# Filter matmuls for two heads at once on 64 columns, half of the time slices during the solve, query projections among the joins

## The chip, the cores and the metric

One Trainium2 chip, eight cores. The batch has four sequences of 512 tokens; a core makes half of one, 256 tokens of its own (and reads the 256 before them), with no exchange between cores. The metric is the device time of one execution in microseconds (us), that of the slowest core; lower is better.

## The reference, cut to what matters

One layer: a gated delta-rule attention with convolution paths, then cross attention to 1,601 context tokens, then a SiLU feed-forward part; a layer norm behind each. All is float32. What the change touches is in the first part, for 256 channels in 4 heads of 64:

```
q, k, v = silu(dwconv(hs @ Wq, 4 taps)), the same with Wk and Wv
u, w    = T @ (v * beta), T @ (k * beta),  T = inv(I - attn) for each chunk
paths   = [dwconv(v, 3 taps), dwconv(v, 15 taps), dwconv(v, 64 taps), delta rule, v]
o       = sum over paths of probs * path;   probs come from statistics of the paths
```

"The filters" below are the three long convolutions of v (3, 15 and 64 taps, each channel with its own taps). "The solve" is the inverse T of blocks of 16, and "the joins" are the products that put blocks of 16 together to 32 and 64.

## The kernel before, in words

It is one hand-ordered program: each engine has its list of instructions, and semaphores tie the lists. No planner chooses an order; what stands first in an engine's list runs first.

**Until the solve.** TensorE (PE) projects keys and values (`project(0)` to `project(3)`; `project(4)` and `project(5)` are the queries), VectorE adds the four taps of the short convolutions, except for the values' second half, whose taps are matmuls with diagonal weights (L737). VectorE then solves all blocks of 16 at once (L1262 to L1271), some 30 small operations one after the other. In that time PE makes the key products (L708), the convolution of L738, the two query projections (L687) and turns the keys (L748, `k_turned`; ScalarE keeps them, L496).

**The joins.** `m1` (L824), `m2` (L832), `m1n` (L844) and `m2n` (L853) are four groups of many small matmuls; each waits for VectorE or ScalarE to keep the group before. Between them PE has fillers: the time slices, the turned values, and `sum_statistics` (L811), which adds up weight rows that GpSimd has summed from five 2 MB loads of gW1 (L405).

**The time slices** (`windows`, L771). For the filters every channel needs overlapping windows of 80 tokens, a window for each 8 outputs. A slice w is four transposes of 80 tokens by 128 channels into one PSUM bank (`WIN_BANK[w % 2]`, banks 5 and 3), and ScalarE moves it to `win` (`keep_win`, L486). There are 16 slices: 8 for each half (ct) of the channels. Slice w waits until slice w - 2 is kept. Two are made ahead of `m1`, six between the joins, and eight in a row after `m2n`.

**The filters** (`filters`, L794). For a channel the matmul has the windows as weights (80 rows, 32 columns: 32 windows of 8 outputs) and the taps as moving data (80 rows, 24 columns: 3 filters at 8 shifts). So one matmul is one channel, 256 in all, and the four heads go to the four quarters of the PSUM partitions. Sixteen channels of each head fill a bank (`FCH = 16`, four groups u), and an eviction of 128 x 384 moves a group to `fir` (ScalarE for even u, L539; VectorE for odd u, L1389). PE takes them in eight units of half a group, 32 matmuls each. Between the units stand the local products (L880), the query norms (L867) and `states_within` (L898), in the order

```
filters(1) local_products(0) query_norms() filters(1) local_products(1)
for t in (0, 2, 3, 1): filters(1) states_within(t)
filters(2)   then the transitions (L924) and the chain of states (L932, L947, L977)
```

When all four groups are kept, eight DMAs (`send_fir`, four each on SP's and ScalarE's queues) spread `fir` over the paths; VectorE sums them for the statistics (L1356, L1362), which PE needs at L1033, behind the fillers of L676.

**Queues.** SP loads gW1 for p = 2 after `m2` (L348), p = 3 and 4 after GpSimd's sums, then comes its `send_fir`, then the later weights. GpSimd scales the turned keys (L425) ahead of its sums 2 to 4.

## Time and profile before

| | us |
|---|---|
| time, median of 3 runs | 174.87 (173.63 to 177.19) |
| the profiled execution | 176.95 |
| its span, the slowest core (core 2) | 175.2 |
| spans of the other cores | 167.2 to 172.4 |
| core 2: first joining product (L824) | 32.45 |
| core 2: first filter matmul (L794) | 53.88 |
| core 2: first transition (L924) | 76.70 |
| core 2: PE busy | 154.3 of 175.2 |

The profile records one execution; its page shows the slowest core, and the trace holds all eight. Times inside it count from the first instruction. PE is TensorE's matmuls, PEld its weight loads, DVE VectorE, ACT ScalarE, POOL GpSimd, SP the queue that issues most DMAs. L794 is line 794 of the kernel. A float32 matmul leaves two records of each kind, a transpose one. "Issue" in a chain of waits is time in which an engine stands still and waits for nothing that the profile shows. PEclk is the granted TensorE clock, 1.00 being 2.4 GHz and 0.50 being 1.2 GHz.

### The profile page before, as it was taken

How to read it: one execution, taken by the hardware profiler on the slowest of the kernel's cores; microseconds unless marked ns; L12 is line 12 of the kernel's file. 1: busy time of each engine (PE TensorE's matmuls, PEld its weight loads, DVE VectorE, ACT ScalarE, POOL GpSimd, SP SyncE). 2: the span in 40 equal slices, each digit the busy share in tenths (PEclk: the TensorE clock that was granted, in tenths of full speed). 3: DMA queues.
4: the chain of work that ended last, by engine and by line, in shares of the span. 5: the costliest groups of instructions: out<-in, count | busy, mean ns of one | idle time of the engine just before them, and what ended most of it. 6: DMA issues, size and time to landing. Idle time of an engine off the chain costs nothing.

```text
span 175.2 us, 4558 instructions; the slowest of 8 cores (167.2 to 175.2 us)
## 1 busy us (share of the span) xinstructions
PE 154.3 (88%) x2010; PEld 123.1 (70%) x2010; DVE 81.3 (46%) x208; ACT 68.7 (39%) x129; POOL 53.7 (31%) x51
## 2 busy tenths in 40 slices
PE   7799998799987982999998999858869999999990
PEld 5349646687856872999776799543445799999980
DVE  1059788873484502024588055482172505034333
ACT  3037115662589810200303685112057394144430
POOL 5051999950069995980030000000020000000000
PEclk9999579855999655555799999975999999999998
DMA  5899999408994292007998999100000000000001
GB/s 78 237 332 324 330 239 183 104 4 273 269 277 157 60 337 90 4 6 178 244 270 231 291 380 343 48 0 0 0 7 0 0 0 0 4 0 0 4 0 60
DMA packets 9986, 23.49 MB, mean 134 GB/s; under 512 B 1549, under 2 KB 7758, under 8 KB 9166
## 3 DMA queue, kind: packets, MB, share of 16 engines
q1 hardware_dynamic: 8574, 22.01, 43.4%
q10 hardware_dynamic: 1392, 1.18, 2.5%
q8 instruction: 16, 0.26, 0.6%
q14 instruction: 4, 0.03, 0.1%
HBM read 22.14 MB, written 0.26 MB: 128 GB/s over the span
## 4 chain that ended last, share of the span: by engine, by line
PE 74%; DVE 10%; ACT 5%; issue 5%; DMA 4%; SPq 0%; DVEq 0%
PE psum L1132 7%; PE psum L1110 7%; PE psum L1183 6%; PE psum L898 5%; PE psum L794 5%; DMA arena<-in_xT_dram 4%; PE psum L771 4%; PE psum L811 4%; PE psum L1191 3%; PE psum L676 3%; PE psum L687 3%; PE psum L995 2%; PE psum L1055 2%; DVE psum L1271 2%; PE psum L1100 2%
## 5 line engine op out<-in xcount | busy, mean ns | idle before, releaser
L405 POOL TENSOR_TENSOR arena<-arena 128x512 f32<-128x512 f32 x35 | 43.9, 1279 | 19.0 <-DMA arena<-in_gW_dram 18.1
L449 ACT ACT_TABLE_LOAD x12 | 15.4, 1283 | 2.5 <-issue 2.3
L1110 PE MATMUL psum<-arena 128*128 128x512 f32 (+1 forms) x32 | 13.9, 582 | 1.4 <-ACT arena L600 1.4
L676 PE MATMUL psum<-arena 128*128 128x256 f32 x42 | 12.6, 455 | 1.2 <-DVE arena L1197 1.2
L436 POOL TENSOR_TENSOR arena<-arena 128x512 f32<-128x512 f32 x1 | 1.3, 1267 | 38.6 <-PE psum L1092 38.6
L794 PE MATMUL psum<-arena 80*32 80x24 f32 x512 | 8.4, 220 | 5.0 <-issue 4.3
L687 PE MATMUL psum<-arena 128*128 128x512 f32 (+1 forms) x24 | 11.5, 618 | 1.2 <-DMA arena<-in_xT_dram 1.2
L1132 PE MATMUL psum<-arena 128*128 128x128 f32 (+1 forms) x104 | 12.2, 276 | 0.0
L1132 PEld LDWEIGHTS psum<-arena 128*128 128x128 f32 (+1 forms) x104 | 11.8, 192 | 0.3 <-ACT arena L632 0.3
L794 PEld LDWEIGHTS psum<-arena 80*32 80x32 f32 x512 | 7.3, 144 | 6.6 <-issue 5.5
L1110 PEld LDWEIGHTS psum<-arena 128*128 128x128 f32 x32 | 6.3, 216 | 7.9 <-issue 6.0
L771 PE MATMUL psum<-arena 128*80 128x128 f32 x64 | 10.4, 314 | 1.4 <-ACT arena L496 0.7
L676 PEld LDWEIGHTS psum<-arena 128*128 128x128 f32 x42 | 9.4, 230 | 2.8 <-DVE arena L1197 1.2
L486 ACT ACTIVATE arena<-psum 80x512 f32<-80x512 f32 x16 | 9.1, 601 | 5.6 <-PE psum L771 5.6
L1183 PE MATMUL psum<-arena 128*128 128x128 f32 x96 | 11.0, 275 | 0.0
L1183 PEld LDWEIGHTS psum<-arena 128*128 128x128 f32 x96 | 11.0, 192 | 0.1
L1213 DVE SCALAR_TENSOR_TENSOR arena<-psum,arena 128x511 f32<-128x511 f32 (+2 forms) x9 | 6.6, 747 | 7.9 <-ACT arena L453 7.7
L771 PEld LDWEIGHTS psum<-arena 128*80 128x80 f32 x64 | 7.6, 135 | 3.2 <-ACT arena L486 1.4
L687 PEld LDWEIGHTS psum<-arena 128*128 128x128 f32 x24 | 5.0, 220 | 6.1 <-issue 3.9
L898 PE MATMUL psum<-arena 128*128 128x128 f32 x32 | 8.3, 441 | 0.0
L1384 DVE COPY arena<-psum 128x512 f32<-128x512 f32 x2 | 1.4, 692 | 14.3 <-PE psum L898 14.3
L898 PEld LDWEIGHTS psum<-arena 128*128 128x128 f32 x32 | 7.1, 328 | 0.2
(201 smaller groups left out, 269.2 us busy)
## 6 DMA issues: line engine op xcount, KB each, us to landing
arena<-in_gW_dram SPq DMA_DIRECT2D x5, 2048.0 KB, 14.1
arena<-in_taps_dram SPq DMA_DIRECT2D x2, 960.0 KB, 28.2
arena<-in_ctxT_dram SPq DMA_DIRECT2D x1, 1601.0 KB, 14.4
arena<-in_ctx_dram SPq DMA_DIRECT2D x1, 1536.0 KB
arena<-in_wgT_dram SPq DMA_DIRECT2D x1, 768.0 KB, 15.9
arena<-in_wuT_dram SPq DMA_DIRECT2D x1, 768.0 KB, 17.1
arena<-in_wdT_dram SPq DMA_DIRECT2D x1, 768.0 KB, 18.5
arena<-in_xT_dram SPq DMA_DIRECT2D x2, 256.0 KB, 6.2
```

The lines of the kernel that those rows point to most:

```text
L405: pool.tensor_tensor(y, x, sl(w1_raw, 0, P, r0 + (n + i) * HF, (1, HF)), ALU.add).then_inc(w1_add, 1)
L449: act.activation(scratch[:, i:i + 1], scratch[:, 0:1], function)
L486: act.activation(sl(win, 0, WIN, ct * P * BLK + b * WPB, (BLK, P), (1, WPB)), bank(WIN_BANK[w % 2], 0, WIN, 0, (1, P), (P, WPB)), ACT.Copy ...
L676: pe.matmul(bank(into, 0, P, 0, (1, 2 * P)), warm[:, 0:P], warm, start=True, stop=True, skip_group_check=True)
L687: last = pe.matmul(bank(PROJ_BANK[n], 0, P, 0, (1, size + before)), sl(w_in, 0, P, k * 3 * D + proj * D + ct * P, (1, P)), sl(xT, 0, P, k ...
L771: last = pe.transpose(bank(WIN_BANK[w % 2], 0, WIN, i * P, (1, P)), sl(vT, 0, P, ct * W + first, (1, WIN)), ident)
L794: last = pe.matmul(bank(FIR_BANK[u], BLK * h, BLK, j * FB * NF, (1, FB * NF)), sl(win, 0, WIN, c * BLK, (1, BLK)), sl(taps, 0, WIN, c * FB ...
L811: last = pe.matmul(bank(W1S_BANK, 0, P, half * D, (1, D)), sl(expand, 0, P, p * P, (1, P)), sl(w1_part, 0, P, p * HF + half * D, (1, D)), ...
L898: last = pe.matmul(bank(4 + t, 0, P, h * 2 * DV, (1, 2 * DV)), sl(u_all, 0, P, (t * H + h) * P, (1, P)), sl(vk, 0, P, uw_of(t, h, 0), (1, ...
L1110: last = pe.matmul(bank(4 * t + c, 0, P, 0, (1, w)), sl(qk, 0, P, k * Q + t * P, (1, P)), sl(ctx_t, 0, P, k * S_CTX + off, (1, w)), start= ...
L1132: last = pe.matmul(bank(2 * t, 0, P, m * P, (1, P)), sl(ctx_n, 0, kv, g * D + m * P, (1, P)), sl(pT, 0, kv, g * Q + t * P, (1, P)), start= ...
L1183: last = pe.matmul(bank(FFN_BANK[n], 0, P, i * P, (1, P)), sl(w, 0, P, k * HID + m * P, (1, P)), sl(x2T, 0, P, k * Q + t * P, (1, P)), sta ...
```

## The change

- A filter matmul takes the windows of two heads as 64 weight columns and the taps of the same two heads as 48 moving columns. There are 128 of them. Each fills 64 partitions with 2 x 2 head combinations; of these only the two of a head with itself are used. A bank holds 8 channels of each head (`FCH = 8`): eight groups of 16 matmuls, eight evictions of 128 x 384, four on each engine. `fir` doubles and gets room of its own behind `w_in`, and `send_fir` picks each head's half.
- Banks for the groups: `FIR_BANK = (3, 0, 2, 3, 0, 2, 3, 2)`; each group from the fourth on waits until the last group in its bank is kept.
- Slices 0 to 7 (the first half of the channels) are made during the solve, in banks 4 and 5: two ahead of the values' convolution, six behind it. Slices 8 and 9 stand after `m1n`, 10 and 11 between the two statistics' sums after `m2n`, 12 to 15 behind them.
- The keys are turned after `m1` (banks 0 and 3), `project(4)` follows, and `project(5)` stands after the first turned values. ScalarE loads its Sqrt and Silu tables before it keeps the keys, and the Silu of the queries comes between slices 11 and 12.
- VectorE: `conv_q(4)` moves behind the transpose, `conv_q(5)` behind the copy of `m1n`, and the four `place` copies behind the copy of `m2n`, ahead of the scaled values.

```diff
--- before.py
+++ after.py
...
-FCH = 16
+FCH = 8
 FGROUPS = DV // FCH
...
-        fir = w_in
+        fir = new(2 * FB * NF * DV, B)
+        top[0] = B + 2 * FB * NF * DV
         a32 = new(TH * C2)
...
                 queue.dma_start(sl(paths, 0, P, t * PT + h * PH, (1, NF * DV)),
-                                sl(fir, BLK * h + n * t, n, 0, (NF * DV, FB), (1, NF * DV))).then_inc(fir_sent, 16)
+                                sl(fir, BLK * h + n * t, n, h % 2 * NF * DV, (2 * NF * DV, FB), (1, NF * DV))).then_inc(fir_sent, 16)
...
-        FIR_BANK, WIN_BANK = (3, 0, 2, 3), (5, 3)
+        FIR_BANK = (3, 0, 2, 3, 0, 2, 3, 2)
+        WIN_BANK = NWIN // CT // 2 * (4, 5) + NWIN // CT // 2 * (5, 3)
+        K_BANK = (0, 3)
...
-            return (bank(FIR_BANK[u], 0, P, 0, (1, FB), (FB, NF), (FB * NF, FCH)),
-                    sl(fir, 0, P, u * FCH, (NF * DV, FB), (DV, NF), (1, FCH)))
+            return (bank(FIR_BANK[u], 0, P, 0, (1, FB), (FB, 2 * NF), (2 * FB * NF, FCH)),
+                    sl(fir, 0, P, u * FCH, (2 * NF * DV, FB), (DV, 2 * NF), (1, FCH)))
...
                 act.wait_ge(win_mm, w + 1)
-                act.activation(sl(win, 0, WIN, ct * P * BLK + b * WPB, (BLK, P), (1, WPB)),
-                               bank(WIN_BANK[w % 2], 0, WIN, 0, (1, P), (P, WPB)), ACT.Copy).then_inc(win_kept, 1)
+                act.activation(sl(win, 0, WIN, ct * P * BLK + b * WPB, (BLK, 2), (2 * BLK, DV), (1, WPB)),
+                               bank(WIN_BANK[w], 0, WIN, 0, (DV, 2), (1, DV), (P, WPB)), ACT.Copy).then_inc(win_kept, 1)
+            keep_win(0)
+            keep_win(1)
             act.wait_ge(v_conv_mm, 1)
             act.activation(conv_dst(3), bank(PROJ_BANK[3], 0, P, 0, (1, W)), ACT.Silu).then_inc(silu_done, 1)
-            for n in (4, 5):
-                act.wait_ge(projected, n + 1)
-                act.activation(conv_y(n), q_src(n, 0), ACT.Copy, scale=conv_w(n, CONV_K - 1)).then_inc(q_tap, 1)
-            for i in range(2):
-                act.wait_ge(k_turned, i + 1)
-                act.activation(k_tok[:, i * 2 * D:(i + 1) * 2 * D], bank(4 + i, 0, P, 0, (1, 2 * D)), ACT.Copy).then_inc(k_kept, 1)
+            for w in range(2, NWIN // CT):
+                keep_win(w)
             load_table(ACT.Sqrt)
...
             act.activation(rn, r2, ACT.Sqrt).then_inc(rooted, 1)
-            for w in range(4):
-                keep_win(w)
             load_table(ACT.Silu)
-            keep_win(4)
-            keep_win(5)
+            for i in range(2):
+                act.wait_ge(k_turned, i + 1)
+                act.activation(k_tok[:, i * 2 * D:(i + 1) * 2 * D], bank(K_BANK[i], 0, P, 0, (1, 2 * D)), ACT.Copy).then_inc(k_kept, 1)
+            def first_tap(n):
+                act.wait_ge(projected, n + 1)
+                act.activation(conv_y(n), q_src(n, 0), ACT.Copy, scale=conv_w(n, CONV_K - 1)).then_inc(q_tap, 1)
+            first_tap(4)
+            first_tap(5)
...
                            ).then_inc(m1n_kept, 1)
-            keep_win(6)
-            act.wait_ge(q_conv, 2)
-            act.activation(qT, y_q, ACT.Silu).then_inc(q_silu, 1)
-            keep_win(7)
+            keep_win(8)
+            keep_win(9)
             act.wait_ge(made, ZEROS_SET)
...
                            ).then_inc(u_all_ready, 1)
-            for w in range(8, NWIN):
+            keep_win(10)
+            keep_win(11)
+            act.wait_ge(q_conv, 2)
+            act.activation(qT, y_q, ACT.Silu).then_inc(q_silu, 1)
+            for w in range(12, NWIN):
                 keep_win(w)
...
             act.activation(rq, r2q, ACT.Sqrt).then_inc(rq_rooted, 1)
+            keep_fir(2)
             keep_uw(3)
-            keep_fir(2)
+            keep_fir(4)
+            keep_fir(6)
             act.wait_ge(fir_act, FGROUPS // 2)
...
             key_norms(1).then_inc(ss_mm, 1)
+            done_win = [0]
+            def windows(count):
+                for w in range(done_win[0], done_win[0] + count):
+                    ct, b = divmod(w, NWIN // CT)
+                    if w == 0:
+                        pe.wait_ge(a_ready, 2)
+                    if w == NWIN // CT + 1:
+                        pe.wait_ge(k_kept, 2)
+                    if w >= 2:
+                        pe.wait_ge(win_kept, w - 1)
+                    if b == 0:
+                        pe.wait_ge(silu_done, 3 + ct)
+                    for i in range(WPB):
+                        first = OWN + FB * (b * WPB + i + 1) - WIN
+                        last = pe.transpose(bank(WIN_BANK[w], 0, WIN, i * P, (1, P)), sl(vT, 0, P, ct * W + first, (1, WIN)), ident)
+                    last.then_inc(win_mm, 1)
+                done_win[0] += count
             project(3)
...
+            windows(2)
             pe.wait_ge(made, DIAGS)
...
             last.then_inc(v_conv_mm, 1)
-            project(4)
-            project(5)
+            windows(NWIN // CT - done_win[0])
...
-            pe.wait_ge(a_ready, 2)
-            turn(kT, (0, 1), 4, k_turned)
-            turn(kT, (2, 3), 5, k_turned)
-            done_win = [0]
-            def windows(count):
-                for w in range(done_win[0], done_win[0] + count):
-                    ct, b = divmod(w, NWIN // CT)
-                    if w == 0:
-                        pe.wait_ge(k_kept, 2)
-                    if w == 1:
-                        pe.wait_ge(silu_done, 4)
-                    if w >= 2:
-                        pe.wait_ge(win_kept, w - 1)
-                    if b == 0:
-                        pe.wait_ge(silu_done, 3 + ct)
-                    for i in range(WPB):
-                        first = OWN + FB * (b * WPB + i + 1) - WIN
-                        last = pe.transpose(bank(WIN_BANK[w % 2], 0, WIN, i * P, (1, P)), sl(vT, 0, P, ct * W + first, (1, WIN)), ident)
-                    last.then_inc(win_mm, 1)
-                done_win[0] += count
             done_fir = [0]
-            HALF = FCH // 2
-            def filters(halves):
-                for i in range(done_fir[0], done_fir[0] + halves):
-                    u, half = divmod(i, 2)
-                    if i == 0:
+            def filters(count):
+                for u in range(done_fir[0], done_fir[0] + count):
+                    if u == 0:
                         pe.wait_ge(win_kept, NWIN)
...
                         pe.wait_ge(vb_ready, 1)
-                    if u == 3:
-                        pe.wait_ge(fir_act, 1)
-                    for j in range(half * HALF, (half + 1) * HALF):
-                        for h in range(H):
-                            c = h * DV + u * FCH + j
-                            last = pe.matmul(bank(FIR_BANK[u], BLK * h, BLK, j * FB * NF, (1, FB * NF)),
-                                             sl(win, 0, WIN, c * BLK, (1, BLK)), sl(taps, 0, WIN, c * FB * NF, (1, FB * NF)),
+                    if FIR_BANK[u] in FIR_BANK[:u]:
+                        before = max(i for i in range(u) if FIR_BANK[i] == FIR_BANK[u])
+                        pe.wait_ge((fir_act, fir_dve)[before % 2], before // 2 + 1)
+                    for j in range(FCH):
+                        for ct in range(CT):
+                            d = u * FCH + j
+                            last = pe.matmul(bank(FIR_BANK[u], DV * ct, DV, j * 2 * FB * NF, (1, 2 * FB * NF)),
+                                             sl(win, 0, WIN, (ct * DV + d) * 2 * BLK, (1, 2 * BLK)),
+                                             sl(taps, 0, WIN, (ct * P + d) * FB * NF, (DV * FB * NF, 2), (1, FB * NF)),
                                              start=True, stop=True, skip_group_check=True)
-                    if half:
-                        last.then_inc(fir_mm, 1)
-                done_fir[0] += halves
+                    last.then_inc(fir_mm, 1)
+                done_fir[0] += count
...
-            windows(2)
-            pe.wait_ge(k_kept, 1)
+            pe.wait_ge(win_kept, NWIN // CT - 1)
             pe.wait_ge(u32_ready, 1)
...
             last.then_inc(m1_mm, 1)
-            windows(2)
+            pe.wait_ge(silu_done, 4)
+            turn(kT, (0, 1), K_BANK[0], k_turned)
+            turn(kT, (2, 3), K_BANK[1], k_turned)
+            project(4)
             pe.wait_ge(u32_ready, 2)
...
             turn(vT, (0, 1), 2, v_turned)
-            windows(2)
-            sum_statistics(2)
+            pe.wait_ge(k_kept, 1)
+            project(5)
...
             windows(2)
-            sum_statistics(2)
             pe.wait_ge(t32_done, 1)
...
             turn(vT, (2, 3), 7, v_turned)
+            sum_statistics(2)
+            windows(2)
+            sum_statistics(2)
             windows(NWIN - done_win[0])
...
             filters(2)
-            pe.wait_ge(fir_dve, 1)
+            pe.wait_ge(fir_act, 3)
...
             join(3)
-            conv_q(4)
             dve.wait_ge(m2_mm, 1)
...
             dve.transpose(t32_sum, u32).then_inc(t32_done, 1)
-            conv_q(5)
+            conv_q(4)
...
             dve.tensor_copy(sl(m1_next, 0, C2, 0, (1, TH * C2)), bank(6, 0, C2, 0, (1, TH * C2))).then_inc(m1n_kept, 1)
+            conv_q(5)
             dve.wait_ge(made, ZEROS_SET)
-            place(0)
-            place(1)
             dve.wait_ge(rooted, 1)
...
             dve.tensor_copy(sl(u_all, 0, C2, C2, (P, TH), (1, C2)), bank(4, 0, C2, 0, (C2, TH), (1, C2))).then_inc(u_all_ready, 1)
+            for q in range(NQ):
+                place(q)
             scale_v(0)
-            place(2)
-            place(3)
             scale_v(1)
...
+            keep_fir(1)
             keep_uw(2)
-            keep_fir(1)
+            keep_fir(3)
             keep_uw(1)
-            keep_fir(3)
+            keep_fir(5)
+            keep_fir(7)
             dve.wait_ge(made, EYE2_MADE)
```

## Rows read from the trace of the kernel before

**Rows 1.** The page: the instruction queue (packets, MB, share) and the chain by engine

```profile
q8 instruction: 16, 0.26, 0.6%
...
PE 74%; DVE 10%; ACT 5%; issue 5%; DMA 4%; SPq 0%; DVEq 0%
```

**Rows 2.** Busy time by stretch: core 2, us with instructions; then PEclk, DMA share, GB/s

```profile
58.00:77.00 19.00, 15.28 (x440) 13.82 (x440) 3.54 (x8) 4.27 (x9) 16.83 (x14) 0.50 0.32 114
```

**Rows 3.** The cores: span and mean granted clock

```profile
core 5: 172.4 us, clock 0.888
```

**Rows 4.** Chain of waits, core 1, joins and slices: start us, us, what

```profile
35.03 1.13 issue
...
37.56 0.87 PE psum L771 x8
...
44.02 0.45 PE psum L771 x4
...
50.16 0.75 PE psum L794 x50
```

**Rows 5.** Chain of waits, core 5, filter stage

```profile
52.12 0.75 PE psum L794 x50
...
63.36 2.89 issue
...
69.58 2.01 PE psum L898 x8
...
73.07 0.84 PE psum L924 x37
73.91 1.49 issue
```

**Rows 6.** Chain of waits, core 6, filter stage

```profile
56.55 0.61 PE psum L880 x16
...
60.98 1.09 PE psum L898 x8
...
66.89 0.68 PE psum L794 x50
```

**Rows 7.** Chain of waits, core 0, filter stage and statistics

```profile
51.29 0.75 PE psum L794 x50
...
52.65 0.98 PE psum L867 x8
...
55.13 1.05 PE psum L880 x16
...
59.18 1.00 PE psum L794 x64
...
90.26 0.23 PE psum L1033 x2
```

**Rows 8.** Busy time by stretch, core 0 (columns as in rows 2)

```profile
62.00:64.00 2.00, 0.24 (x27) 0.14 (x17) 0.82 (x2) 0.00 (x0) 1.92 (x2) 1.00 0.04 8
64.00:66.00 2.00, 1.40 (x12) 1.35 (x13) 0.00 (x0) 0.00 (x0) 1.86 (x3) 0.58 0.03 8
```

**Rows 9.** Timeline of core 2: start us, us, what, idle before

```profile
22.88 1.05 PE L708 MATMUL psum<-arena 64*32 64x32 f32 x64
...
27.39 1.92 PE L687 MATMUL psum<-arena 128*128 128x260 f32 x8
...
29.15 1.03 PE L748 MATMUL psum<-arena 128*128 128x128 f32 x8
```

**Rows 10.** Timeline of ScalarE, core 0

```profile
57.46 0.47 ACT L539 ACTIVATE arena<-psum 128x384 f32<-128x384 f32 x1
...
88.38 0.28 ACT L559 ACTIVATE arena<-arena 128x40 f32<-128x40 f32 x1 [1.03 <-DVE arena L1422]
```

**Rows 11.** Timeline of VectorE, core 0

```profile
46.24 2.87 DVE L1327 COPY arena<-arena 32x512 f32<-32x512 f32 x2
...
61.67 0.69 DVE L1384 COPY arena<-psum 128x512 f32<-128x512 f32 x1 [4.64 <-PE psum L898]
```

## The prediction, made before the result was known

> **What bounds the kernel now.** I read the page first. TensorE (PE) makes 74% of the chain that ended last, "issue" another 5% [rows 1]; a change pays only through PE's order of work. The cores come next: core 2, on which the page stands, is the slowest, and it ran the middle of the kernel at half the TensorE clock [rows 2]. The profiled execution took 176.95 us, 1.75 us more than core 2's 175.2. With core 2 like the rest it would have been core 5's 172.4 [rows 3] + 1.75 = 174.15 us, 0.7 us under the median of the three runs, 174.87. I therefore make the sum on core 5 and carry it to the median.
>
> Then the chain of waits, stage by stage. The reader should see four things. (a) From the first joining product to the first filter the chain is PE's; the last 6.1 us of it in core 1, 44.02 to 50.16, are eight time slices, in which PE and ScalarE's eviction take turns [rows 4]. (b) From the first filter to the transitions PE never waits for another engine, yet 20.95 us pass in core 5, 52.12 to 73.07 [rows 5]. (c) Two things make it long. One is the clock: 2.01 or 1.09 us for the same eight records of L898 [rows 5, 6], 1.00 or 0.68 us for a unit of 64 filter pairs, of which some records are missing in the second row [rows 6, 7]. The other is pauses named "issue", in the same place on every core: in the middle of the fifth filter unit (2.89 us in core 5) and in the middle of the transitions (1.49) [rows 5]. (d) In such a pause PE, ScalarE and the data queues are quiet, while 8 GB/s over 2 us, 16 KB, still come in; the page counts 16 instruction packets of 0.26 MB, 16 KB each, for some 4,000 PE records [rows 1, 8]. My reading: PE eats 256 instructions (128 load-and-multiply pairs) faster than the next block arrives. After the pause the clock has dropped from 1.00 to half, and the next units run at the slow rate [rows 8].
>
> **Part 1, filters.** The loop now makes 256 matmuls, seen as 512 loads and 512 multiplies; it will make 128, 256 of each, with 64 weight columns and 48 moving columns in place of 32 and 24. A unit (there stay eight, at the same places) falls from 64 pairs to 32. What does a new pair cost? Now: 0.68 us / 64 = 10.6 ns at the high clock, 1.00 / 64 = 15.6 ns at the low one [rows 6, 7]. The key products (64 rows by 32 columns, eight places of the array) cost the same, 1.05 / 64 = 16.4 ns at the low clock [rows 9], so this is a floor per pair and not the array's time; half the pairs would halve it, if the array could follow. The nearest row for 64 columns is L880, whose pairs also alternate between the two column halves of the array: 0.61 / 16 = 38 ns high, 1.05 / 16 = 66 ns low, a change of shape included [rows 6, 7]. L924, which changes row halves too, gives 0.84 / 37 = 23 ns high [rows 5]. Bounds for a unit of 32: 0.34 us (floor alone) to 1.22 high; 0.5 to 2.1 low. I take values near L880, less part of its change of shape: 1.05 high, 1.85 low. So the unit gets dearer, by 0.37 us at the high clock and 0.85 at the low.
>
> A rule speaks against the change here. By the Trainium skill ("TensorEngine Tiling (Array Packing)", When to Use Tiling) up to 32 columns allow four tiles at once and up to 64 only two; by that rule the array's own time for the filters doubles, and the trace agrees so far as L880 is far dearer per pair than a filter pair. This is the direction that I took from the rows.
>
> The stage at the high clock throughout: 8 x 1.05 + 2 x 0.61 (L880) + 0.98 (L867) + 4 x 1.09 (L898) = 15.0 us [rows 6, 7]; at the low one 8 x 1.85 + 2 x 1.05 + 1.8 + 4 x 2.01 = 26.7 (1.8 is 0.98 scaled as L898). A new wait: unit four needs bank 3 back from ScalarE, whose first filter eviction ends 57.93 us in core 0, 6.65 us after the first filter [rows 7, 10]; at the high clock unit four comes 6.4 us after it, so 0.3 us. The eighth unit waits for VectorE's third eviction, queued behind its copy after the last L898: 0.69 [rows 11] and some 0.5 against 1.05 of unit seven, 0.2. Evictions double to eight, each 0.47 us as on ScalarE now [rows 10], beside PE and on engines that wait for PE through most of the stage. The pauses: at 33 ns a pair 128 pairs last over 4 us, and the loop has half the blocks, so I cost the pause in unit five at 0. Low clock: the chain keeps one low stretch of some 6 us at the start (the slices before it are sparse as now) but not the second, which followed the pause [rows 8]. Six us low do 3.5 us of high-clock work: +2.5. Stage: 15.0 + 0.5 + 2.5 = 18.0 against 20.95 in core 5: **-3.0**. The pause in the transitions (1.49), which came after 128 quick filter pairs, shrinks to about 0.2: **-1.3**. Behind it PE has a reserve: ScalarE's root of the statistics ends at 88.66 in core 0, PE is done with its filler at 90.26 [rows 7, 10]; 1.6 us cover this 1.3.
>
> **Part 2, slices and query projections.** Eight of 16 slices (two in 0.87 us in a row, 0.7 each when paced by ScalarE [rows 4]) move into the solve; out of it go two projections and the turned keys, 1.92 and 1.03 us [rows 9]. In core 2 the convolution ends at 27.4, where the projections begin [rows 9]. After: two slices ahead of it (+1.0), and six behind, paced by ScalarE at 0.66, 3.95 in all: 32.4 us. The first joining product starts at 32.45 now in core 2 (the table above), so the slices just fit. I take **+0.4** on the joins' start; if ScalarE did not hide behind PE here, its eight evictions are 4.9 us. The ends are 0 and +1.5.
>
> In the joins: between the first and second product two slices (0.87) go, turned keys and one projection come (1.03 + 0.96 [rows 9]): +1.1, but core 1 has a pause of 1.13 there, which the slower instructions fill: 0 [rows 4]. The second projection (four of the eight records, 0.96 [rows 9]) takes the place of two slices (0.87) [rows 4]. The statistics' sums are the same. At the end the eight paced slices, 6.1 us, become two in a row and four paced: 0.9 + 2.9. With 0.4 of core 1's 6.1 being a pause, **-1.9** (at the low clock the added matmuls eat most of it: 0 to -2.3). On VectorE the four copies into the solved matrix now all stand between the last join and the scaled values. Two of them took 2.87 us while GpSimd was adding [rows 11], so four are 5.7 at most; PE asks for the values in unit three, over 8 us after that join, so 0. The first query convolution moves behind the transpose and ends, by VectorE's order, about when the third product does: 0. On SP the third load of gW1 waits for the second product, which does not move. The filters' own DMA keeps its pieces and starts 0.55 us after the last unit, as now.
>
> **The sum**: +0.4 - 1.9 - 3.0 - 1.3 = -5.8 on core 5. Against 174.87 that is 169.1. The slowest of eight cores decides, and low clock then costs a unit 0.8 in place of 0.32 now: a core with two us more of it adds 0.9. **Forecast 170.0 us**, -2.8%.
>
> **The rivals.**
> *The pauses give back only what the array takes.* The low clock holds some 12 of the stage's us, as in core 0 now; stage 21.5 and, with the slices, 173.5 us. For it: two low stretches in nearly every core. Against: the second began at the pause. Chance 0.28.
> *Slower: wide filters at the low clock.* The place is the units of L794; the price 0.85 us each. If the slowest core stays low from first filter to transitions, as core 2 did (58 to 77 us at 0.50 [rows 2]), its stage is 26.7 against 20.95: +5.7, with -1.3 for the pause and, at the low clock, nothing from the slices 178 to 180 us, say 179. It decides from about 20 of 27 us. For it: core 2 now. Against: seven cores recovered. Chance 0.10.
> *Loads in single file.* If a load of 64 columns cannot run beside that of the other half, its price is half that of L867's 128 columns, 0.98 / 8 = 122 ns [rows 7], 61 ns: 32 pairs 1.95 us, 8 x 0.9 more than I took: 177. Against: 32 columns would then cost 30 ns, and the pair takes 10.6. Chance 0.03.
> By the Trainium skill ("TensorE: Matmul & The Clock Gate", LDWEIGHTS (loading the stationary operand)) a load costs by its columns; by that rule 256 x 64 columns are no less than 512 x 32 and filters gain nothing. The trace does not agree with loads in single file.
> *High clock throughout.* Stage 15.5: 166.8 us. Core 6 had its last units at the high clock [rows 6]. Chance 0.15.
> *The slices do not hide*: PE reaches the joins 1.5 us late or more, VectorE and ScalarE chains with it: 171.8. Chance 0.07.
>
> **How the numbers follow.** Forecast 0.37. A measurement here tells about 2%, 3.5 us, from no change: 171.4 is the border of faster, 178.4 of slower. Faster: 0.37 x 0.85 + 0.15 + a part of the others = 0.51. Slower 0.10. Same 0.39. Range 166 to 177: it drops the single-core low case and half of the best.
>
> **What would show it.** Right: L794 256 records, near 33 ns apart at clock 1.00; no "issue" over 1 us inside it or L924; first filter 1 to 2.5 us earlier; first joining product not later than 33; clock low once. Wrong: filter units over 1.2 us at clock 1.00 (the array), a stage low in more than one stretch (the clock has another cause than the pause), PE waiting for L539 or L1389 over 0.5 us, or the pause merely moved to other lines.

## The result and the profile after

**The change makes the kernel slower: 180.12 us median (179.62 to 183.36, six executions) against 175.49 (173.63 to 179.53, six) of the kernel before beside it; ratio 1.0275, 95% interval 1.0217 to 1.0332.** The prediction said 170.0, range 166 to 177. Medians are of all executions, but a ratio with an interval leaves out those in which one die ran over 1% longer than the other at a lower granted clock, or which took over 1.5% more than the kernel's best.

The page of the kernel after (core 3, span 177.7 us): first the instruction queue and the chain by engine, which answer to [rows 1], then the filter's group, where 256 records of 306 ns stand for the 128 wide matmuls.

```profile
q8 instruction: 14, 0.23, 0.5%
...
PE 76%; DVE 10%; issue 4%; ACT 4%; DMA 4%; SPq 0%; DVEq 0%
...
L803 PE MATMUL psum<-arena 80*64 80x48 f32 x256 | 15.4, 306 | 0.7 <-ACT arena L491 0.7
```

The chain of waits of core 0 of the kernel after, from the end of the slices through the filters; it answers to [rows 7] and, in the transitions, to [rows 5] (start us, us, what). L803 is the filters, L892 the local products, L879 the norms, L910 the dense groups (L898 before), L936 the transitions (L924 before).

```profile
47.35 0.94 issue
...
51.17 1.14 PE psum L803 x32
52.30 0.61 PE psum L892 x16
...
53.90 1.87 PE psum L803 x32
...
56.82 1.88 PE psum L803 x32
58.70 2.01 PE psum L910 x8
...
72.36 3.59 PE psum L803 x64
75.95 1.54 PE psum L936 x48
```

Busy time by stretch in core 3 of the kernel after (PE, PEld, DVE, ACT, POOL with instructions; then PEclk, DMA share, GB/s), to be read against [rows 2] and [rows 8]:

```profile
48.00:50.00 2.00, 0.00 (x0) 0.00 (x0) 0.00 (x0) 0.00 (x0) 1.18 (x1) 1.00 1.05 279
...
60.00:70.00 10.00, 10.00 (x120) 9.16 (x120) 1.43 (x4) 1.98 (x6) 7.46 (x7) 0.50 0.61 185
70.00:76.00 6.00, 6.00 (x74) 5.59 (x71) 0.95 (x2) 0.98 (x2) 5.92 (x6) 0.50 0.01 3
```

Three things are to be seen. In core 0 the first unit and L892 run at the high clock (1.14 and 0.61 us), then every unit takes 1.87 or 1.88 us and every L910 2.01. In core 3 PE is busy for the whole of 60 to 76 us, and yet the granted clock is 0.50. And in the whole chain of the stage there is no "issue" any more: the pauses of [rows 5] are gone, but one of 0.94 us stands ahead of it among the slices (3.41 us in core 3, where nothing computes on PE from 48 to 50 us while the data queues are full).

The starts of the lines that part the stages, means over the eight cores of one traced execution each, in us:

| | third product (m1n) | fourth (m2n) | first filter | first transition | output states' first matmul | stage, filter to transition |
|---|---|---|---|---|---|---|
| before | 41.7 | 44.8 | 52.7 | 72.8 | 83.1 | 20.1 |
| after | 39.7 | 42.8 | 52.8 | 78.2 | 87.3 | 25.3 |
| wide_only | 41.2 | 44.4 | 52.2 | 76.8 | 86.3 | 24.6 |
| moves_only | 39.3 | 42.6 | 53.0 | 73.1 | 83.1 | 20.2 |
| before_dense | 42.6 | 45.8 | 53.4 | 72.1 | 84.7 | 18.7 |
| after_dense | 38.7 | 41.9 | 52.8 | 71.3 | 79.0 | 18.6 |
| dense_first | 39.5 | 42.5 | 53.2 | 70.7 | 78.7 | 17.5 |

The filter stage is 5.2 us longer, the transitions 1.2 shorter, and the 2.0 us won before the fourth product are lost again before the first filter. That is 4.2 us later at the output states, and the medians differ by 4.6.

### The profile page after: what moved, and what is told of

It is laid out like the page before. It is cut to its first block, busy times and chain, and to the rows that moved or that the text cites. A ratio compares the mean times of both kernels' runs of the same rounds, so it can differ in the third digit from the quotient of the medians.

```text
span 177.7 us, 4052 instructions; the slowest of 8 cores (169.8 to 177.7 us)
## 1 busy us (share of the span) xinstructions
PE 157.6 (89%) x1754; PEld 126.3 (71%) x1754; DVE 81.1 (46%) x210; ACT 69.5 (39%) x131; POOL 53.5 (30%) x51
## 3 DMA queue, kind: packets, MB, share of 16 engines
q1 hardware_dynamic: 8574, 22.01, 44.8%
## 4 chain that ended last, share of the span: by engine, by line
PE 76%; DVE 10%; issue 4%; ACT 4%; DMA 4%; SPq 0%; DVEq 0%
PE psum L803 8%; PE psum L1122 7%; PE psum L1144 7%; PE psum L1195 6%; PE psum L910 5%; DMA arena<-in_xT_dram 4%; PE psum L700 4%; PE psum L1203 3%; PE psum L689 3%; PE psum L820 3%; PE psum L757 2%; PE psum L1007 2%; PE psum L1067 2%; DVE psum L1283 2%; DVE arena L1280 2%
## 5 line engine op out<-in xcount | busy, mean ns | idle before, releaser
L1122 PE MATMUL psum<-arena 128*128 128x512 f32 (+1 forms) x32 | 14.8, 612 | 1.4 <-ACT arena L613 1.4
L803 PE MATMUL psum<-arena 80*64 80x48 f32 x256 | 15.4, 306 | 0.7 <-ACT arena L491 0.7
L803 PEld LDWEIGHTS psum<-arena 80*64 80x64 f32 x256 | 14.2, 225 | 2.2 <-ACT arena L491 1.1
L689 PE MATMUL psum<-arena 128*128 128x256 f32 x42 | 12.6, 455 | 1.2 <-DVE arena L1209 1.2
L757 PE MATMUL psum<-arena 128*80 128x128 f32 x64 | 9.8, 298 | 4.0 <-issue 3.4
L700 PE MATMUL psum<-arena 128*128 128x512 f32 (+1 forms) x24 | 11.5, 614 | 1.2 <-DMA arena<-in_xT_dram 1.1
L910 PE MATMUL psum<-arena 128*128 128x128 f32 x32 | 8.3, 441 | 0.0
L910 PEld LDWEIGHTS psum<-arena 128*128 128x128 f32 x32 | 7.1, 328 | 0.4
```

Of the source, the lines that this page charges most:

```text
L689: pe.matmul(bank(into, 0, P, 0, (1, 2 * P)), warm[:, 0:P], warm, start=True, stop=True, skip_group_check=True)
L700: last = pe.matmul(bank(PROJ_BANK[n], 0, P, 0, (1, size + before)), sl(w_in, 0, P, k * 3 * D + proj * D + ct * P, (1, P)), sl(xT, 0, P, k ...
L757: last = pe.transpose(bank(WIN_BANK[w], 0, WIN, i * P, (1, P)), sl(vT, 0, P, ct * W + first, (1, WIN)), ident)
L803: last = pe.matmul(bank(FIR_BANK[u], DV * ct, DV, j * 2 * FB * NF, (1, 2 * FB * NF)), sl(win, 0, WIN, (ct * DV + d) * 2 * BLK, (1, 2 * BLK ...
L910: last = pe.matmul(bank(4 + t, 0, P, h * 2 * DV, (1, 2 * DV)), sl(u_all, 0, P, (t * H + h) * P, (1, P)), sl(vk, 0, P, uw_of(t, h, 0), (1, ...
L1122: last = pe.matmul(bank(4 * t + c, 0, P, 0, (1, w)), sl(qk, 0, P, k * Q + t * P, (1, P)), sl(ctx_t, 0, P, k * S_CTX + off, (1, w)), start= ...
```

## The experiments

**Which half of the change.** wide_only is the kernel before with the wide filters, their banks, evictions and DMAs, and nothing moved; moves_only is the kernel after with the narrow filters.

```diff
 wide_only: before with
-FCH = 16          # and 32 x 24 filter matmuls
+FCH = 8           # and 64 x 48
 moves_only: after with
-FCH = 8
+FCH = 16
```

> The kernel before with the wide filters alone (64 weight columns, 48 moving columns, eight groups and evictions); slices, projections and keys stay where they were. Theory A (wide filters keep the TensorE clock at its low level from the first units to the transitions, narrow ones let it rise): units of 1.88 us, filter stage (first filter to first transition) 24.5 to 27 us on nearly all cores against a mean of 20.1, no pause over 1 us in the stage nor in the transitions, time 178 to 181 us, ratio 1.02 to 1.035. Rival B (the clock fell because of the moved slices and the pause that now stands in them, and the width only sets the price): with the slices where they were, the clock rises once after some 6 us as before, stage 18 to 20 us, time 171 to 174.

> The kernel after with the narrow filters of before (32 weight columns, 24 moving, four groups), everything else as after: slices in the solve, projections and turned keys in the joins. Theory A: the clock rises in the filter stage as in the kernel before, stage near 20 us, first filter 0 to 2 us earlier than before (52.7 us mean), time 172.5 to 175.5, ratio 0.985 to 1.0. Rival B: the clock stays low through the whole stage here too; narrow units then cost 1.00 us each, stage 22.5 to 23, time 177 to 179.

wide_only took 180.35 us (178.99 to 181.61, four) beside 174.91 of before, ratio 1.0344 (1.0192 to 1.0496): it is slower, and only whether by more than 2% is left open. moves_only took 175.21 (174.52 to 175.86, four) beside the same 174.91, no change. The whole loss is the wide filters'. Chain of core 3 of wide_only (L796 the filters, L900 the dense groups):

```profile
59.59 1.88 PE psum L796 x32
61.47 2.01 PE psum L900 x8
...
75.14 3.59 PE psum L796 x64
```

Chain of core 3 of moves_only (L754 the slices, L801 the narrow filters, L908 the dense groups):

```profile
49.25 3.95 issue
53.20 3.17 PE psum L754 x14
...
67.69 2.35 issue
...
73.22 1.37 PE psum L908 x8
```

With narrow filters the pauses inside the stage are back and the clock comes up inside it in seven of the eight cores (here L908 at 1.37); in wide_only it comes up in none. The pause in the slices is there without wide filters, so it belongs to the moves: it eats what they win.

**Dense groups in a row.** If the clock is the loss, the same matmuls in another order should give it back. In after_dense and before_dense the four L910 (L898) groups follow each other.

```diff
-            for t in UW_ORDER:
-                filters(1)
-                states_within(t)
-            filters(2)
+            filters(1)
+            for t in UW_ORDER:
+                states_within(t)
+            filters(5)
```

> The kernel after with one change of order on TensorE: the four groups of states_within (L910, 128 x 128 by 128) stand in a row behind the third filter unit, and the other five units follow in a row. Theory A with its mechanism (it is the mixture of wide units and dense matmuls that does not lift the clock; 8 us of dense matmuls alone do): the clock reaches 1.00 within those 8 us, the last groups of L910 take 1.1 us and the five units behind them start at 1.14 us each, stage 19 to 22 us, time 173 to 177. If the wide units pull it down again: the units go back to 1.88 within some 4 us. If the clock is low in that part whatever PE does: stage 25 as after, 180.

> The kernel before with the same change of order: four groups of L898 in a row behind the third filter unit, five narrow units in a row behind them. Theory A: the clock is high by the end of the dense stretch; the five narrow units take 0.7 us each with a pause of 1 to 3 us in them for instructions, since 320 pairs now come in a row; stage 18.5 to 21 us, time 173 to 176. If the pauses grow with the number of narrow units in a row (the instruction stream is the limit): pauses of 4 us or more in total, no gain or a loss, 175 to 178.

after_dense: 172.12 us (171.1 to 172.59, four), ratio 0.9882 (0.9756 to 1.0009). Its median is 2.8 us under the kernel before beside it, where the kernel after was 4.6 above: the order is worth some 7 us to the wide filters. That it is faster than the kernel before is not shown, since the interval takes in 1. before_dense: 175.86 (ten), ratio 1.0106 (1.0065 to 1.0148): about 1% slower, if anything. Chain, then stretches, of core 3 of after_dense:

```profile
54.70 1.88 PE psum L803 x32
56.57 5.67 PE psum L910 x32
62.25 4.83 PE psum L803 x160
```

```profile
58.00:60.00 2.00, 2.00 (x11) 2.00 (x11) 0.00 (x0) 1.08 (x3) 1.92 (x3) 0.50 0.95 410
60.00:62.00 2.00, 2.00 (x18) 2.00 (x16) 0.69 (x1) 0.60 (x1) 2.00 (x2) 0.87 0.71 303
62.00:64.00 2.00, 2.00 (x65) 1.88 (x65) 0.64 (x2) 0.00 (x0) 1.78 (x3) 1.00 0.03 8
```

The clock goes up inside the dense block, and the next five units take 4.83 / 5 = 0.97 us each at 1.00: the wide filters do not pull it down at once. In the traced execution it rose inside the dense block in all eight cores. The narrow filters do not gain from the same order: the stage of before_dense is 1.4 us shorter than that of before (18.7 against 20.1), but from the transitions to the output states it takes 2.3 us more (12.6 against 10.3). The chain of core 0 (L794 the filters, L932 behind the transitions) shows it: the 320 narrow pairs in a row hold two pauses, and the clock is low again behind them (L932 at 1.71).

```profile
57.12 5.24 PE psum L898 x32
62.35 1.04 PE psum L794 x71
63.39 1.60 issue
64.99 1.31 PE psum L794 x83
66.30 2.69 issue
...
73.57 1.71 PE psum L932 x56
```

**What keeps the clock down.** Three kernels change only the size of the units between the dense groups. wide_half leaves out every second channel's filters, and wide_few three quarters of those of units two to seven, so their outputs are not the reference's and their times stand for nothing but the clock.

```diff
 wide_half:    -for j in range(FCH):                    +for j in range(0, FCH, 2):
 wide_few:     -for j in range(FCH):                    +for j in range(FCH if u in (0, 7) else 2):
 narrow_twice: -for j in range(half * HALF, ...):       +for j in 2 * tuple(range(half * HALF, ...)):
```

> The kernel after, with only every second channel's filter matmuls: a unit is 16 pairs in place of 32. It leaves half of the filter channels out, so its output is not the reference's and its time stands for nothing but the clock. Theory A (the clock stays low because the slow-fed filter units take too large a part of the time between the dense groups of L910): a unit is 0.94 us at the low clock, so the dense groups again hold 2.01 of 2.95 us, 68%, as in the kernel before, and the clock rises in the stage in most cores; the last dense group takes 1.1 us and the stage from first filter to first transition is 16 to 18 us against 25.3. Rival B (64 weight columns hold the clock low by themselves, whatever their share): granted clock 0.50 to the transitions as after, every dense group 2.0 us, stage 25.3 minus 8 x 0.94 = 17.8. The two differ in the dense groups and the granted clock, not in the stage's length.

> The kernel after, with 4 wide pairs in place of 32 in units two to seven, units one and eight whole. It leaves three quarters of those units' channels out, so its time stands for nothing but the clock. A unit of 4 pairs is about 0.25 us at the low clock, the dense groups' share among them 89%. Theory B2 (wide pairs hold the clock low by the time they take): with so little of them the clock rises after the second or third dense group as in the version with dense groups in a row (5.7 us for four groups, the last at 1.1). Rival (something else in the kernel after, such as the order ahead of the filters, holds the clock low): granted clock 0.50 through all four groups, 2.0 us each.

> The kernel before, with the matmuls of each filter unit issued twice (64 pairs become 128, about 2.0 us at the low clock, as long as a wide unit's 1.88). Same output. Theory B2 (narrow pairs, four quarters of the array in turn, count as work for the clock, and wide ones, two halves in turn, do not): the clock rises in the stage after 6 to 8 us in most cores as in the kernel before, and later dense groups of L898 take 1.1 us. Rival A2 (only the share of time in dense groups counts, 50% here as after against 67% before): granted clock 0.50 in all cores to the transitions, every dense group 2.0 us.

The share of the dense groups below is 2.01 us over 2.01 plus a unit, at the low clock and without pauses; the granted clock was read core by core, in one traced execution of each kernel, in stretches of 0.25 us. moves_only is the narrow filters with all else as after, so it is what wide_half is to be held against.

| | unit | dense share | cores whose clock comes up inside the stage |
|---|---|---|---|
| before | 64 narrow, 1.00 us | 67% | 7 of 8: five after 3 to 7 us low, one after 10, one after 14 |
| moves_only | 64 narrow, 1.00 us | 67% | 7 of 8: three after 7 us low, four after 14 to 17 |
| narrow_twice | 128 narrow, 1.85 us | 52% | 8 of 8: seven after 14 to 21 us low, one after 27 |
| wide_few | 4 wide, 0.60 us | 77% | 5 of 8, after 7 to 10 us low |
| wide_half | 16 wide, 1.03 us | 66% | none |
| after, wide_only | 32 wide, 1.88 us | 52% | none |

Chain of core 4 of wide_half, one group and unit of four alike, and its stretch:

```profile
61.18 2.01 PE psum L910 x8
63.18 1.03 PE psum L803 x16
```

```profile
61.00:72.00 11.00, 11.00 (x84) 9.95 (x82) 1.58 (x3) 2.06 (x5) 10.45 (x9) 0.50 0.50 192
```

Chain of core 2 of wide_few, where the clock rises in the second group:

```profile
58.86 0.60 PE psum L803 x8
59.46 1.89 PE psum L910 x8
61.35 0.37 PE psum L803 x8
61.72 1.09 PE psum L910 x8
```

Chain of core 1 of narrow_twice, where it rises at about 67 us, in spite of pauses:

```profile
60.66 2.90 issue
...
67.46 0.80 issue
...
68.99 1.09 PE psum L898 x8
```

Neither theory holds whole. By share alone wide_half should have behaved as before and moves_only, and its four dense groups all took 2.0 us: the width matters. But narrow_twice, with half its time in narrow pairs, stayed low about twice as long as before or more, and among the wide kernels the clock came up only at 77%, so the share matters too, and the rise within 6 to 8 us that theory B2 wanted did not come. At equal shares (66 and 67%, 52 and 52%) the narrow units let the clock up and the wide ones do not. What in a wide pair makes the difference stays open. In wide_few three cores stayed low to the end of the filters at 77%, with nothing in their chains that sets them apart; that is open as well. (Its unit took 0.60 us and not the expected 0.25: a unit of 4, 16 and 32 pairs takes 0.60, 1.03 and 1.88 us at the low clock, so a short one costs more than its pairs.) wide_half took 173.93 us (median of two executions), wide_few 173.43 (two) and narrow_twice, with twice the filter matmuls, 191.77 (one).

**What a wide pair costs.** wide_grouped takes the 32 pairs of a unit by column half in place of in turn.

```diff
-                    for j in range(FCH):
-                        for ct in range(CT):
+                    for ct in range(CT):
+                        for j in range(FCH):
```

> The kernel after, with the 32 pairs of a unit ordered by column half: 16 on the first, then 16 on the second, in place of the two in turn. Theory L (a pair's 58 ns at the low clock is paid because a load cannot run beside a multiply in the same columns; turns between the halves hide part of it): a unit gets dearer, 2.2 to 3.0 us at the low clock, and the time is 183 to 190 us. Rival M (the turns are what costs, as a change of place): a unit gets cheaper, 1.0 to 1.5 us at the low clock, time 174 to 178. If nothing overlaps either way, it stays at 1.9 us and 180 us.

191.43 us, one execution, and in the chain of core 5:

```profile
66.37 3.20 PE psum L803 x32
```

3.20 / 32 = 100 ns a pair against 59, more than the 2.2 to 3.0 us a unit that were expected. So work in one column half runs in part beside work in the other; whether it is a load beside the multiply before it, as theory L has it, no row tells apart. By the Trainium skill ("TensorE: Matmul & The Clock Gate", The mechanism) loads overlap with multiplies in flight only where the row groups differ. This trace does not agree in so far as all these pairs have the same 80 rows, and yet the order of the column halves makes 59 or 100 ns of a pair.

**The pause in the slices.** dense_late_load and dense_early_load move SP's third load of gW1 (2 MB) behind the last slice, and ahead of the second product.

```diff
 dense_late_load:   -sp.wait_ge(m2_mm, 1)   +sp.wait_ge(win_kept, NWIN)
 dense_early_load:  -sp.wait_ge(m2_mm, 1)
```

> after_dense with SP's load of the third piece of gW1 held back until all slices are kept, instead of until the second joining product. Theory A (the pause of 0.9 to 3.9 us in the last slices is PE's instruction block arriving late behind this load's 2 MB): no pause over 0.5 us in the slices, first filter at 50 to 51 us in place of 52.8; GpSimd's sums come some 10 us later, which may delay the statistics. Rival B (the block arrives late whatever else moves): the pause stays at 1 to 4 us and the first filter at 52 to 53 us.

> after_dense with the same load sent as soon as its buffer is free, ahead of the second joining product (at about 26 us instead of 36). Theory A (the load delays the instruction block of the slices): the load is over by some 40 us, so the pause in the slices goes or moves to the joins; first filter 50.5 to 52, time 170 to 172 us. Rival B (the pause has nothing to do with the load): first filter stays 52 to 53 us, time 171 to 173 us. If the load now delays the joins themselves, the second product comes later than 35.5 us and the time is over 173 us.

With the late load the slices have no pause and the first filter stands at 49.1 us (mean) in place of 52.8. With the early one the pause moves to where the load now is, the joins: the fourth product at 49.1 in place of 41.9, the first filter at 58.5. Chain of core 2 of dense_early_load (the two pauses stand inside the second and the third product) and its stretch:

```profile
35.82 3.38 issue
...
43.51 3.51 issue
```

```profile
36.00:40.00 4.00, 0.80 (x87) 0.79 (x86) 0.00 (x0) 0.85 (x2) 2.04 (x2) 1.00 1.11 410
```

So these pauses belong to the load: they begin while it fills the queues and end at the latest when it has drained. (In core 2 the DMA share falls from 0.86 at 43 to 44 us to 0.10 at 46 to 47, and PE goes on at 47.02.) The page of the kernel after counts 14 instruction packets of 0.23 MB, 16 KB each, and by the Trainium skill ("Runtime: NRT & Kernel Launch", Terms) the engines' instructions are refilled in blocks of 16 KiB; that PE waits for such a block behind the load is the reading that fits, not something that a row names. Neither version is faster than after_dense's 172.12 (late 175.52 us, one execution; early 175.75 and 179.25): the late load leaves GpSimd's sums late, which the chain of core 2 of dense_late_load shows, and the filters' own DMA is held up in turn (L1045 at 93.6 us, mean, against 90.8).

```profile
48.66 10.66 DMA arena<-in_gW_dram
...
59.38 4.98 POOL arena L410 x4
...
72.41 10.08 DMA arena<-arena
```

**A version that beats both.** dense_first has one filter unit ahead of the dense groups and seven behind; dense_w1x also sends SP's load of w1_x as soon as the last filter is made, ahead of the filters' DMA.

```diff
 dense_first:
-            filters(1)                # behind query_norms
             local_products(1)
-            filters(1)
             for t in UW_ORDER:
                 states_within(t)
-            filters(5)
+            filters(7)
 dense_w1x:
+            sp.wait_ge(fir_mm, FGROUPS)
+            sp.dma_start(w1_x ...)    # from behind send_fir(sp, 0)
             sp.wait_ge(fir_act, FGROUPS // 2)
```

> after_dense with only one filter unit ahead of the four dense groups (order: one unit, local products, norms, local products, four L910 groups, seven units). Theory A (four dense groups in a row raise the clock, and all that stands ahead of them runs low): two units less run at 1.88, so 2 x (1.88 - 0.97) = 1.8 us off the stage, which goes from 18.6 to about 16.8; but the end is now ScalarE's and the filters' own DMA, so the time falls by 0 to 1.8 us: 170.3 to 172.1. Rival B (the clock falls again after some time in filters alone): the last of the seven units take 1.88 us, stage 18 to 20, time 172 to 174.

> dense_first with SP's load of w1_x (512 KB, it lands at 85.3 us in core 1 there and L1005 waits for it) sent as soon as the last filter is made, ahead of the filters' own DMA, which then leaves SP some 0.7 us later. If that load sets the end of the statistics: L1005 starts at 81 to 82 us and L1043 up to 1.5 us earlier, time 170 to 171 us. Rival (VectorE's sums of the paths, which wait for the filters' own DMA, set it): L1043 comes 0 to 0.7 us later, time 171 to 172.5 us.

> dense_w1x once more, beside runs of the kernel before. If the low clock of the filter units is the whole loss and dense groups in a row take it away, the time is 168 to 172 us, 0.96 to 0.98 of the kernel before. Rival: the earlier 168.1 was one lucky execution, and the wide filters with this order are at 173 to 176 us, no change.

> dense_first once more, on the same chip as dense_w1x. If w1_x set the end of the statistics, it is 0.5 to 1.5 us slower than dense_w1x; if VectorE's sums did, it is equal or up to 0.7 us faster. Against the kernel before 0.97 to 0.985.

dense_first: 171.49 us (170.67 to 175.13, six) beside 175.77 of before, then 171.06 (169.6 to 173.42, five) beside 176.58; ratios of the medians 0.976 and 0.969, without an interval. By only those executions that would enter a ratio with one they are 0.980 (two against six) and 0.990 (three against a single one of before). It is faster in both series; whether by more than 2% is not settled. The stage is 17.5 us (mean; 18.0 in the second trace) and was forecast at 16.8. Chain of core 3 of the second trace:

```profile
46.71 3.95 issue
...
60.42 6.37 PE psum L910 x32
66.78 6.69 PE psum L803 x224
...
77.39 7.74 DMA arena<-in_gW_dram
```

Seven units take 6.69 us, 0.96 each. In all 16 cores of the two traces the clock rose inside the dense block, as in after_dense, and in 15 it stayed up to the transitions. In core 6 of the first trace it fell at 67.5 us, behind a pause among the units, and the rest of them ran low:

```profile
61.72 4.09 PE psum L803 x135
65.82 0.78 issue
66.60 4.30 PE psum L803 x89
```

What is late next is no longer PE: it waits for w1_x, queued on SP behind the filters' DMA. dense_w1x does not settle whether that is worth anything: of ten executions in two series three took 168.09, 170.91 and 172.48 us, the other seven 174.29 to 185.41 (medians 180.6 and 174.3). The statistics' transpose starts at 88.3 and 89.4 us (means) there, at 89.4 and 89.7 in dense_first. dense_first is the version to keep.

## Why the prediction was wrong, point by point

- **The failed step is the term "low clock once, 6 us, +2.5" in Part 1.** The clock fell at about the place expected, by the slices or the first units, and did not come back: from 60 us to the transitions it was 0.50 in all eight cores, and in core 0 it had been so since 54. The stage became 26.9 us in core 3 (54.26 to 81.12) and 25.3 in the mean, where 18.0 was forecast. The bound for the low clock throughout, 26.7, was right, and so was the rival made of it, 179 us, which had a chance of 0.10. The rise was taken from seven cores of the kernel before, as if it were the stage's own; but its mix of work was what the change altered. The low share of dense work after (52% against 67%) could be worked out from the same rows. The experiments show that share and width both count; what in a wide pair holds the clock down stays open.
- **The second low stretch was put down to the pause** in unit five [rows 8]. Without any pause the clock is low for longer, and in narrow_twice it rises between pauses. The clock did fall behind pauses (before_dense, core 6 of dense_first), but not behind each: in core 6 of the kernel before it was still at 1.00 from 65.54 us, the end of the pause of 2.86 us, to 67.5. The absence of pauses does not keep it up or bring it back.
- **The unit's price** was right: 1.05 high and 1.85 low forecast, 0.96 to 1.14 and 1.88 measured.
- **The pauses in the filters and in the transitions** went as forecast (0, and transitions to output states 1.2 us shorter against 1.3). 
- **Part 2, -1.9 us**: the fourth product did come 2.0 us earlier, but the first filter did not (52.8 against 52.7). Pauses of over 0.3 us between 44 and 54 us came to 2.1 us a core (0.4 to 3.7, in every core), against 0.5 before (in three cores). The forecast had two pauses going and none coming; the "pause merely moved to other lines" was named as a sign of error and given no price.
- **The start of the joins**, +0.4 forecast, came 0.4 earlier (32.2 against 32.6); no more than the spread between cores.
- **Waits of units for evictions** (0.3 and 0.2) never decided after: at 1.88 us a unit both evicting engines were done in time. In dense_first, at 0.96 us, the last eviction (0.57) stands on the chain.
- What made the error so large is that both sides hang on the clock: the same 128 matmuls cost 8 x 0.96 = 7.7 us or 8 x 1.88 = 15.0.

## What to carry to other kernels

Before pricing slower, fewer matmuls, work out both levels of the clock and ask what other work in that stretch brought it up until now, and what part of the time that work still has; PE at 100% busy is no sign of a high clock. Where a kernel mixes dense and small matmuls, put the dense ones in a row and the small ones behind them: here that order is worth some 7 us with wide filters and nothing with narrow ones. In these runs a pause named "issue" under a large load went where the load went, so before counting on work moved beside a load, ask where the pause will stand then.

## What the runs showed of the hardware

- The granted clock stayed at 0.50 (1.2 GHz) for over 20 us with PE busy without a gap (core 3 of after, 60 to 76 us wholly busy), in every core, with 32 wide pairs between groups of eight 128-wide records. At about equal shares of time in dense groups (66 and 67%; 52 and 52%) it rose with narrow units and not with wide ones.
- With four dense groups in a row (32 records of 128 x 128 by 128) it rose inside that block in all 24 cores of three traces (after_dense, dense_first twice). Once up, it stayed at 1.00 through seven wide units in a row (6.69 us) and to the transitions in 23 of the 24; in the one where it fell there was a pause of 0.78 us among the units.
- Pairs of 80 x 64 by 48, in turn between two column halves: 30 ns at the high clock and 59 at the low; in the same half 100 at the low. Four quarters of 32 columns by 24: 10.6 and 15.6.
- Beside a 2 MB load PE stood for up to 4 us at a time in the slices (4.23 in core 6 of after_dense), and up to 5 in the joins with the load moved there (5.04 in core 7 of dense_early_load), with nothing that the profile shows to wait for; with the load behind the slices there was no pause of over 0.3 us in them.
